# Issuing all fills of the expert regions ahead of the first expert loop

**Profiler page.** One profiled execution on the slowest core, in us unless ns is written; L12 is line 12 of the kernel. 1 busy time (PEld: TensorE's weight loads), 2 busy tenths in 40 slices (PEclk: granted clock), 3 DMA queues, 4 the chain that ended last, 5 costly groups with the idle time before them and its releaser, 6 DMA issues.

```text
span 947.5 us, 20174 instructions
## 1 busy us (share of the span) xinstructions
PE 792.8 (84%) x5040; PEld 544.4 (57%) x5041; DVE 641.8 (68%) x1884; ACT 536.9 (57%) x1158; POOL 465.4 (49%) x631
## 2 busy tenths in 40 slices
PE   3449989899026899999999999999999996899980
PEld 1118888888013455555555555455555386899970
DVE  6774444444018887888989889888888453756647
ACT  2375555555010576766676666766766763567750
POOL 5186656642668215337466474352422437675540
PEclk9759999999557999999999999999999997999995
DMA  9206767674161321424224251331511112232219
GB/s 329 66 7 159 182 178 183 177 182 124 27 179 46 111 71 38 146 48 146 64 81 125 47 163 44 113 86 35 161 31 30 39 44 60 66 87 73 78 55 262
DMA packets 98647, 98.15 MB, mean 104 GB/s; under 512 B 9968, under 2 KB 82928, under 8 KB 96464
## 3 DMA queue, kind: packets, MB, share of 16 engines
q1 hardware_dynamic: 89936, 79.08, 29.7%
q0 software_dynamic: 8640, 18.24, 7.0%
HBM read 42.29 MB, written 53.94 MB: 102 GB/s over the span
## 4 chain that ended last, share of the span: by engine, by line
PE 73%; DVE 10%; POOL 6%; issue 6%; DMA 2%; ACT 2%; SPq 0%; DVEq 0%; POOLq 0%; ACTq 0%
PE psum L1219 14%; PE psum L1240 13%; PE psum L1228 11%; PE psum L1112 8%; PE psum L1101 7%; PE psum L1130 6%; PE psum L1143 6%; DVE neg_max L1688 3%; POOL rows L544 1%; PE psum L1175 1%; ACT tile_row L1005 1%; DMA xn<-y_rows 1%; POOL y_rows L725 1%; DVE x L1611 1%; PE psum L1092 1%
## 5 line engine op out<-in xcount | busy, mean ns | idle before, releaser
L1688 DVE TENSOR_REDUCE neg_max<-psum 128x1 f32<-128x512 f32 x512 | 329.0, 683 | 52.2 <-PE psum L1219 48.8
L947 ACT ACTIVATE xn<-psum 128x512 f32<-128x512 f32 x512 | 277.7, 598 | 137.1 <-PE psum L1228 135.4
L1219 PE MATMUL psum<-kx,qx 128*128 128x512 f32 x512 | 232.0, 461 | 6.7 <-DVE neg_max L1688 5.0
L1228 PE MATMUL psum<-qx,kx 128*128 128x512 f32 x512 | 202.4, 400 | 1.1 <-ACT xn L947 1.1
L1219 PEld LDWEIGHTS psum<-kx,qx 128*128 128x128 f32 x512 | 99.0, 194 | 139.6 <-DVE neg_max L1688 120.6
L1240 PE MATMUL psum<-xn,vx 128*32 128x512 f32 x1024 | 136.4, 605 | 0.7 <-ACT xn L947 0.7
L1228 PEld LDWEIGHTS psum<-qx,kx 128*128 128x128 f32 x512 | 96.8, 190 | 26.5 <-ACT xn L947 15.5
L725 POOL DMA_INDIRECT y_rows<-ys,row_to x71 | 69.3, 976 | 64.6 <-DVE ys L1602 52.9
L701 POOL DMA_INDIRECT xs<-xn_rows,token x71 | 67.6, 952 | 65.8 <-PE psum L1092 57.6
L1112 PE MATMUL psum<-w_all,hT 128*128 x568 | 79.6, 283 | 11.5 <-issue 10.3
L1112 PEld LDWEIGHTS psum<-w_all,hT 128*128 128x128 f32 x568 | 69.1, 192 | 19.5 <-issue 18.8
(11 more groups left out here) (213 smaller groups left out, 976.2 us busy)
## 6 DMA issues: line engine op xcount, KB each, us to landing
x_slots<-unfilled SPq DMA_DIRECT2D x32, 576.0 KB
qk_rows<-q_parts SPq DMA_DIRECT2D x16, 512.0 KB
qk_rows<-k_parts SPq DMA_DIRECT2D x16, 512.0 KB, 3.7
qx<-qk_rows SPq DMA_DIRECT2D x32, 256.0 KB
kx<-qk_rows SPq DMA_DIRECT2D x32, 256.0 KB
rows<-x_slots SPq DMA_DIRECT2D x71, 72.0 KB
w_all<-in_experts SPq DMA_DIRECT2D x8, 578.0 KB, 8.6
y_slots<-ys SPq DMA_DIRECT2D x71, 64.0 KB, 1.5
```

The costliest lines, as they stand in the source:

```text
L947: nc.scalar.activation(probs[:, c % 2, j, :], ps_st[place], ACT.Exp, scale=HD ** -0.5).then_inc(exp_sb, 1)
L1219: nc.tensor.matmul(bank, qx[:, g, j, c * P:(c + 1) * P], kx[:, g, j, :], start=True, stop=True).then_inc(s_ps, 1)
L1228: nc.tensor.matmul(ps_st[place], kx[:, g, j, c * P:(c + 1) * P], qx[:, g, j, :], start=True, stop=True).then_inc(st_ps, 1)
L1688: nc.vector.tensor_reduce(neg_max[:, g % 2, j, c:c + 1], bank, AX.X, ALU.max, negate=True).then_inc(s_max, 1)
```

**Old kernel.**

| | before |
|---|---|
| time, median of 3 runs | 949.2 us (947.47 to 950.65) |
| profiled execution: time, span | 949.26 us, 947.5 us |
| PE busy | 792.8 us (84%) |
| DVE busy | 641.8 us (68%) |
| ACT busy | 536.9 us (57%) |
| POOL busy | 465.4 us (49%) |
| fills | 32 of 576.0 KB, issued from 76.7 to 221.7 us, and one of 72.0 KB at 227.0 us |
| mean DMA share, 24 to 47 us, 47 to 71 us | 0.21, 0.03 |
| mean DMA share, 95 to 142 us, 142 to 200 us | 0.71, 0.69 |

**Computes.**

```python
def _L0_attn_ref(x, Wq, bq, Wk, bk, Wv, bv, Wo, bo):       # 16 heads of 8
    q, k, v = proj(Wq, bq), proj(Wk, bk), proj(Wv, bv)
    scores = jnp.einsum('bqhd,bkhd->bhqk', q, k) * scale
    probs = jax.nn.softmax(scores, axis=-1)
    out = jnp.einsum('bhqk,bkhd->bqhd', probs, v).reshape(B, S, HIDDEN)
    return jnp.einsum('bsh,oh->bso', out, Wo) + bo

def _L0_ffn_ref(x, Wr, br, W1, b1, W2, b2):                # 8 experts, 2 for each token
    scores = jnp.einsum('bsd,de->bse', x, Wr) + br
    _, topk_idx = jax.lax.top_k(scores, K)
    indicator = jax.nn.one_hot(topk_idx, E, dtype=scores.dtype).sum(-2)
    weights = jax.nn.softmax(jnp.where(indicator > 0, scores, neg_inf), axis=-1)
    for i in range(E):
        xi = x * indicator[..., i:i + 1]
        h = jax.nn.relu(jnp.einsum('bsd,dh->bsh', xi, W1[i]) + b1[i])      # 512 wide
        yi = jnp.einsum('bsh,hd->bsd', h, W2[i]) + b2[i]
        out = out + yi * weights[..., i:i + 1]
    return out

x = x + 0.5 * _L0_ffn_ref(_layernorm(x), ...)
x = x + _L0_attn_ref(_layernorm(x), ...)
x = x + 0.5 * _L0_ffn_ref(_layernorm(x), ...)
```

**Patch.** The fills leave the first expert loop. SyncE issues all 33 of them in one go behind the eight stores of normalized rows, ahead of the first result store, after a wait for POOL's constants (the tile `unfilled`), which are ready by then. The bytes and the number of transfers stay.

```diff
@@ store_results
                 for t in range(NT):
                     sp.wait_ge(y_sb, done(t))
                     sp.dma_start(y_slots[t * P:(t + 1) * P], ys[:, t % AHEAD, :]).then_inc(y_stored[t % AHEAD], 16)
-                    if t % 2 == 0:
-                        fill(t // 2)
@@ block.sync
             for q in range(TT // 4):
                 sp.wait_ge(xn_ready, q + 1)
                 sp.dma_start(xn_rows_v[:, 4 * q:4 * q + 4, :], xn[:, 4 * q:4 * q + 4, :]).then_inc(xn_out, 16)
+            sp.wait_ge(consts, 1)
+            for m in range(FILLS):
+                fill(m)
             store_results()
             sp.wait_ge(at_consts, CONSTS)
             attention()
```

**Effect.** About level: a run takes 0.42% more time than it did.

| | before | after |
|---|---|---|
| median | 949.31 us (8 runs, 946.9 to 950.65) | 952.12 us (8 runs, 951.15 to 954.15) |
| ratio after / before | | 1.0042, 95% interval 1.0028 to 1.0057 |
| profiled span | 947.5 us | 951.9 us |
| issues of the fills, first and last | 76.7, 227.0 us | 25.8, 100.6 us |
| first and last result store issued | 76.3, 237.1 us | 103.0, 241.5 us |

The change costs 2.8 us by the medians and 4.4 us by the two profiled spans. The last result store comes 4.4 us later as well, so the whole difference of the profiles arises in and ahead of the first expert loop.

The account below looks back on a forecast made before the run. The prediction took PE to bound the first expert loop: no gain from removing the fills, a stall of about 19 us moving the end by nearly all of it, PE's lead and lower clock about cancelling; 968 us, between 959 and 976.

Parts of the forecast that it names:

- PE sets the pace, so nobody in the loop waits for the DMA time that the fills take: First expert loop: DVE waits for PE's product, never for a store, so taking the fills out was counted as no gain.
- The stall: First expert loop, tile 4: result due at about 85.5 us, needed store landing at about 104 us, about 19 us lost.
- the 265 GB/s of the forecast: Ahead of the loop: rate assumed for fills, first gathers and stores, taking about 74 us, until about 102 us.
- as was forecast for the gathers: Ahead of tile 4: slower gathers were to be hidden in the same stall of about 19 us.
- How the stores were held up: First result stores: issued at 76.3 us and later, standing on the same queue behind the fills, landing at about 104 us.
- The lower clock after the stall: When PE starts again: a lower clock takes about as much as PE's tiles ahead give back, about 1 to 2 us.
- What PE had ready ahead: After the stall: two tiles that PE has ahead give back about 1 to 2 us.

**Why the prediction was wrong: half of the sum was right, the other half was taken as zero.**

**The measured outcome.** The kernel took 952.12 us against 949.31, ratio 1.0042 (1.0028 to 1.0057); 968 was forecast, 959 at least. The direction is right, the size seven times too large (19 us against 2.8), and the direction is partly luck, since a term of almost the same size was left out. The main cause is that two effects of some 20 us each nearly cancel: the fills ahead of the loop block SyncE and stall the loop (18.1 us wait, fifth result 22.8 us late), and the loop behind them runs without fills that had stretched PE's register load of the expert's number, which each tile needs, from 300 to as much as 959 ns (66 tiles at 2.03 us instead of 2.31, 18.4 us). With the register loads of PE and ScalarE taken out of both versions the same change costs 24.1 us (919.01 to 943.13), against 2.8 with them; that shows both terms at once. A tile of the loop then takes 1.88 us with fills and 1.90 without.

**The step that failed: PE sets the pace, so nobody in the loop waits for the DMA time that the fills take.** By this step the prediction put the gain from a loop without fills at nothing; it was 18.4 us. The step rested on the waits of VectorE, which waits for PE's product and never for a store. That is true, but that PE is last doesn't say that PE is busy. The page before had the sign: 18.8 us of idle "issue" time ahead of the weight loads of the second product and 10.3 us ahead of its matmuls. "Issue" is time in which an engine waits for nothing that the profile shows; the prediction has no term for it. The program has a register load just there, and the trace has its duration: 297 ns at least, 562 in the median, 959 at most. A fixed cost doesn't spread threefold. In the second expert loop, with the same load and no fills, the same trace has 296, 302 and 434 ns. Those two lines would have given the missing term as an estimate: 0.26 us more in the median for each of 66 tiles is about 17 us.

**The stall was forecast nearly at its size.** The fifth result was forecast at about 104 us instead of 85.5, some 19 us late. It came at 107.2 us instead of 84.4, 22.8 us late, of which 18.1 us stand as VectorE's wait for a store. The parts differ. The fills drained more slowly than the 265 GB/s of the forecast, at 244 GB/s from 32 to 66 us, so the first store landed at 107.2 us and not at 104. The first gathers were slowed by the fills: PE waited 9.8 us for the first rows instead of 6.0, and its first transpose began at 74.6 us instead of 69.9 (1.0 us of that was there before the first gather). The register loads of the first tiles took about 960 ns. Both made VectorE arrive late at its wait, which hid them, as was forecast for the gathers.

**How the stores were held up was only half right.** They were forecast to be issued in time, from 76.3 us on, and to queue behind the fills. In fact SyncE couldn't issue them: each fill's issue took 2.3 us instead of 0.44, and the first store went out at 103.0 us and landed 4.2 us later. With 20 fills ahead and 13 in the loop SyncE is free at 70.4 us, VectorE has no wait for a store, and the kernel takes 940.0 us, ratio 0.9908 (0.9883 to 0.9932).

**The lower clock after the stall came as forecast, at a somewhat higher price.** PE idled from 92.8 to 107.8 us. Its granted clock was 0.54 from 96 to 100 us, 0.50 (1.2 GHz) from 100 to 112 us, and 1.00 (2.4 GHz) again from 116 us. The three results behind the sixth (108.2 to 116.4 us) took 8.3 us, the next three 5.6, so the clock cost about 2.7 us where 1 to 2 were forecast. What PE had ready ahead gave back about 1.0 us: the sixth result came 0.9 us behind the fifth, and not 1.9. Both stand within the 18.4 us, which are what is left after them.

**What makes the loads slow.** When 31 of the fills, still in the loop, copied from DRAM to DRAM, with a DMA share of 0.69 as before (187 against 178 GB/s), PE's loads fell back to 301 ns in the median and the kernel took 929.4 us in one run, against 948.33. So it takes fills that read SBUF, and not DMA traffic in general. The small result stores read SBUF too, and in the changed kernel behind the fills, with only those and the gathers going on, PE's loads stayed at 297 to 331 ns; what it is about the fills beyond that stays open. The Trainium skill, "SBUF — State Buffer", section "SBUF: two separate sides", says that engine ports and DMA ports cannot contend with each other. The trace agrees for operands: eight weight loads of a product took 0.97 us beside the fills and without them. The sequencers' register loads did slow beside the fills, so what holds for operands can't be carried over to them; by which path they reach SBUF no run here shows. The Trainium skill, "DMA: Bandwidth & Descriptors", section "Latency and other measured facts", puts the floor of a `tensor_load` at about 600 ns. Here the quiet ones took 297 to 331 ns on PE, so by the trace the floor is lower, and beside the fills the load took 932 to 1127 ns.

**What to carry to other kernels.**

Before background transfers are called free, look at the idle time marked "issue" on the busiest engine and at the instruction that stands there; a register load whose maximum is three times its minimum may be held up by the traffic beside it, and its quiet value can often be read from another stage of the same trace. Bulk transfers put ahead of a stage must be issued and drained before that stage needs the same queue: at 2.3 us for 576 KB, 20 fills fitted into the idle time and 33 didn't. Changing where a fill comes from (DRAM instead of SBUF) gained more here, 18.9 us in one run, than either change of when it goes (8.3 us gained, 2.8 us lost).

**What the runs showed of the hardware.**

- A register load from SBUF by TensorE's sequencer took 297 to 331 ns with no fill in flight and 932 to 1127 ns with fills from SBUF in flight without a break; with fills from DRAM at the same DMA share it took 297 to 313 ns.
- Eight weight loads of TensorE took 0.97 us beside the fills and without them.
- SyncE's issue of a 576 KB fill took 0.44 us in the median with other work between the fills, and 2.3 us on average in a row of 32, at 8.9 us from issue to landing.
- Fills that run alone, SBUF to DRAM in rows of 576 bytes, moved 244 GB/s at a DMA share of 0.96.
